# A bias moved from a TensorE pass into the split of a recurrence's result, and the low half of that split moved from GpSimd to VectorE

## What was changed

`bias_row` and its operands are dropped: the 48 matmuls on TensorE, the two broadcasts of bb/(1-lambda) on VectorE, and the two additions to `bcr`, which now holds bc alone. Instead bb/(1-lambda) (`bbc`, one value for each partition and block of 256 columns) is added where the scan's result is split. ScalarE makes `hh` in 8 pieces for each chunk with the constant as the activation's bias; VectorE makes `hl` in 8 pieces of 128x256 as (gS + bbc) - hh; GpSimd no longer has that work. The order on VectorE changes: `h_lo` stands among the pieces of the Wc split, then before `scan(6)`, and in the loop after `mm3_evac`; `z_evac(0, 0)` and `z_evac(0, 1)` move from behind `rhs_clip(6)` to ahead of `rhs_clip(5)`.

```diff
 # GpSimd
                     if i < 2:
-                        e.wait_ge(v_bc, 2)
+                        e.wait_ge(ld_bc, 16)
                         e.wait_ge(v_cl, 2)
...
-                def h_lo(m):
-                    c, h = m // 2, m % 2
-                    e.wait_ge(a_hh, m + 1)
-                    if c >= 2:
-                        e.wait_ge(p_m2, 4 * c - 4)
-                    e.tensor_tensor(hl[c & 1][:, h * 1024:(h + 1) * 1024], gS[:, h * 1024:(h + 1) * 1024],
-                                    hh[c & 1][:, h * 1024:(h + 1) * 1024], OP.subtract).then_inc(g_hl, 1)
...
-                    if s + 2 < NH:
-                        h_lo(s + 2)
 # TensorE
-                def bias_row():
-
-                    e.wait_ge(v_bb, 2)
-                    for h in range(2):
-                        idx = 0
-                        for t, (bt, wt) in enumerate(((qT[0], wch), (qT[1], wch), (qT[0], wcl))):
-                            for kk in range(NDT):
...
-                                ins = e.matmul(ps3[h][:], bt[:, kk * 128:(kk + 1) * 128],
-                                               wt[:, kk * D + h * 512: kk * D + (h + 1) * 512],
-                                               start=(idx == 0), stop=(idx == 23))
-                                idx += 1
-                        ins.then_inc(p_bc, 1)
...
                     if h == 0:
-                        e.wait_ge(a_hh, 2 * c + 2)
+                        e.wait_ge(a_hh, 8 * c + 8)
...
                         if t == 2 and h == 0:
-                            e.wait_ge(g_hl, 2 * c + 2)
+                            e.wait_ge(v_hl, 8 * c + 8)
...
-                    if s == 0:
-                        bias_row()
 # VectorE
+                def h_lo(m):
+                    c, h = m // 2, m % 2
+                    if c >= 2:
+                        e.wait_ge(p_m2, 4 * c - 4)
+                    for j in range(4 * h, 4 * h + 4):
+                        e.wait_ge(a_hh, 8 * c + j + 1)
+                        e.scalar_tensor_tensor(hl[c & 1][:, j * CT:(j + 1) * CT], gS[:, j * CT:(j + 1) * CT],
+                                               bbc[:, j:j + 1], hh[c & 1][:, j * CT:(j + 1) * CT],
+                                               OP.add, OP.subtract).then_inc(v_hl, 1)
...
-                bbb = bbc.unsqueeze(2).broadcast_to([128, NDT, 128])
-                e.tensor_copy(qT[0][:].rearrange("p (k f) -> p k f", k=NDT), bbb).then_inc(v_bb, 1)
-                e.wait_ge(v_bb, 1)
-                e.tensor_tensor(qT[1][:].rearrange("p (k f) -> p k f", k=NDT), bbb,
-                                qT[0][:].rearrange("p (k f) -> p k f", k=NDT), OP.subtract).then_inc(v_bb, 1)
...
                     scan(2 + k)
+                h_lo(0)
                 for k in range(2, NDT):
                     wc_lo(k)
+                h_lo(1)
...
                 rhs_max(2)
-                for h in range(2):
-                    e.wait_ge(p_bc, h + 1)
-                    if h == 0:
-                        e.wait_ge(ld_bc, 16)
-                    e.tensor_tensor(bcr[:, h * 512:(h + 1) * 512], ps3[h][:],
-                                    bcr[:, h * 512:(h + 1) * 512], OP.add).then_inc(v_bc, 1)
...
                 for j in range(4, 8):
                     rhs_max(j)
+                    if j == 6:
+                        z_evac(0, 0)
+                        z_evac(0, 1)
                     rhs_clip(j - 1)
-                z_evac(0, 0)
-                z_evac(0, 1)
                 norm1_t(0)
                 rhs_clip(7)
                 norm1_r(0)
+                h_lo(2)
                 scan(6)
                 absmax(0)
                 scan(7)
                 q_round(0)
+                h_lo(3)
                 z_evac(1, 0)
...
                     mm3_evac(s - 2)
+                    h_lo(s + 2)
                     z_evac(s, 0)
 # ScalarE
-                    e.copy(hh[c & 1][:, h * 1024:(h + 1) * 1024], gS[:, h * 1024:(h + 1) * 1024]).then_inc(a_hh, 1)
+                    for j in range(4 * h, 4 * h + 4):
+                        e.activation(hh[c & 1][:, j * CT:(j + 1) * CT], gS[:, j * CT:(j + 1) * CT], AF.Identity,
+                                     bias=bbc[:, j:j + 1], scale=1.0).then_inc(a_hh, 1)
```

More of the change, by code:

```diff
@@ L115, in build_nc @@
             "g_iota v_id v_set a_lam v_om a_wh v_wl g_wl a_ch v_cl")
-        v_bb, p_bc, v_bc = sems("v_bb p_bc v_bc")
         v_mx, v_cs, a_rA, v_rc, a_rq, p_cs, a_csr = sems("v_mx v_cs a_rA v_rc a_rq p_cs a_csr")
         ld_rT = sems("ld_rT0 ld_rT1")
-        a_xh, g_xl, p_m1, v_scan, a_hh, g_hl = sems("a_xh g_xl p_m1 v_scan a_hh g_hl")
+        a_xh, g_xl, p_m1, v_scan, a_hh, v_hl = sems("a_xh g_xl p_m1 v_scan a_hh v_hl")
         g_xc, g_xb, p_m2, v_z, v_s1, v_t, a_s1, v_r1 = sems("g_xc g_xb p_m2 v_z v_s1 v_t a_s1 v_r1")
@@ L368, in mm2 @@
                         if t == 2 and h == 0:
-                            e.wait_ge(g_hl, 2 * c + 2)
+                            e.wait_ge(v_hl, 8 * c + 8)
                         for kk in range(NDT):
+                            if i == 0 and h == 0 and t == 0:
+                                e.wait_ge(a_ch, kk + 1)
+                            if i == 0 and h == 0 and t == 1:
+                                e.wait_ge(v_cl, kk + 1)
                             ins = e.matmul(ps2[h][:], ht[p][:, kk * CT + to: kk * CT + to + 128],
@@ L448, in scan @@
                     if c:
-                        e.wait_ge(a_hh, 2 * (c - 1) + g // 2 + 1)
-                        e.wait_ge(g_hl, 2 * (c - 1) + g // 2 + 1)
+                        e.wait_ge(a_hh, 8 * (c - 1) + 2 * g + 2)
+                        e.wait_ge(v_hl, 8 * (c - 1) + 2 * g + 2)
                         e.wait_ge(v_scan, 2 * (n - 4) + 2)
@@ L666, in rhs_q @@
                     e.wait_ge(v_rc, j + 1)
-                    if j < 2:
-                        e.wait_ge(p_bc, 2)
-                    else:
+                    if j >= 2:
                         e.wait_ge(ld_rT[j % 2], 16 * (j // 2))
```

## The computation

```python
lam = sigmoid(log_lambda_raw)
x_b = einsum('btd,ed->bte', x, Wb) + bb
values = (1.0 - lam) * x_b
h_all = linear_recurrence(lam, values)          # h[t] = lam * h[t-1] + values[t]
out = einsum('btd,ed->bte', h_all, Wc) + bc
z = layernorm(out + x) * gamma + beta
x = layernorm(x + z)
...
q_lhs = clip(round(x / lhs_scale), -127, 127)   # one scale for each row
q_rhs = clip(round(rhs / rhs_scale), -127, 127) # one scale for each column
x = layernorm(x + (q_lhs @ q_rhs) * lhs_scale * rhs_scale)
```

## Where the time went without the edit

| what | value |
|---|---|
| time, median of 3 runs (lowest to highest) | 1604.64 us (1603.61 to 1605.49) |
| time of the profiled execution | 1604.32 us |
| its span on the slowest core | 1602.4 us |
| spans of the eight cores | 1598.9 to 1602.4 us |
| granted TensorE clock, mean of a core | 0.996 to 0.997 |
| TensorE busy | 1572.1 us (98% of the span) |
| VectorE busy | 1095.1 us (68%) |
| ScalarE busy | 761.4 us (48%) |
| GpSimd busy | 657.1 us (41%) |
| chain that ended last: TensorE's share | 94% |

### Profiler output for the unedited kernel

The page is one execution under the profiler, slowest core; times in us unless marked ns, Lnnn a source line. Parts: engine busy times, 40 slices in busy tenths (PEclk is TensorE's granted clock), DMA queues, the critical chain, the costliest instruction groups (busy, mean ns, idle before and its releaser), DMA issues.

```text
span 1602.4 us, 29314 instructions; the slowest of 8 cores (1598.9 to 1602.4 us)
## 1 busy us (share of the span) xinstructions
PE 1572.1 (98%) x10296; PEld 1009.0 (63%) x10296; DVE 1095.1 (68%) x1664; ACT 761.4 (48%) x1250; POOL 657.1 (41%) x264
## 2 busy tenths in 40 slices
PE   6999999999999999999999999999999999999995
PEld 5666666656656656666666666666566566666652
DVE  6987667667667667666676676676676676676666
ACT  5555444444444444444444444444444444444446
POOL 5454344344443443443443443443444434434330
PEclk9999999999999999999999999999999999999998
DMA  9932222222222132122222222222232221222112
GB/s 283 233 95 88 86 66 80 86 67 80 66 87 80 60 92 78 62 83 83 67 79 87 66 80 85 67 80 74 79 80 62 91 80 60 88 81 64 40 47 73
DMA packets 107505, 135.59 MB, mean 85 GB/s; under 512 B 79712, under 2 KB 79712, under 8 KB 106976
## 3 DMA queue, kind: packets, MB, share of 16 engines
q1 hardware_dynamic: 107072, 133.72, 27.5%
q10 hardware_dynamic: 288, 0.01, 0.0%
HBM read 81.27 MB, written 33.55 MB: 72 GB/s over the span
## 4 chain that ended last, share of the span: by engine, by line
PE 94%; DMA 1%; DVE 1%; ACT 1%; POOL 1%; issue 1%; DVEq 0%; ACTq 0%; POOLq 0%; SPq 0%
PE psa L325 40%; PE psb L371 40%; PE psc L391 13%; DMA XT<-xT 1%; PE psc L343 1%; PE psa L391 0%; POOL xl L255 0%; DVE pool L489 0%; POOL wbl L260 0%; DVE stats L497 0%; POOL hl L284 0%; DMA qT<-qb 0%; ACT pool L702 0%; DVE pool L519 0%; ACT pool L713 0%
## 5 line engine op out<-in xcount | busy, mean ns | idle before, releaser
L284 POOL TENSOR_TENSOR hl<-gS,hh 128x1024 bf16<-128x1024 f32 x64 | 138.2, 2159 | 464.1 <-ACT hh L679 464.1
L255 POOL TENSOR_TENSOR xl<-XT,xh 128x1024 bf16<-128x1024 f32 x64 | 148.3, 2317 | 399.2 <-ACT xh L643 399.2
L465 DVE SCALAR_TENSOR_TENSOR pool<-psb,pool 128x512 f32<-128x512 f32 x128 | 88.2, 691 | 275.5 <-PE psb L371 274.9
L325 PE MATMUL psa<-xh,wbh 128*128 128x256 bf16 x2048 | 246.3, 274 | 12.6 <-ACT wbh L649 10.0
L325 PE MATMUL psa<-xl,wbh 128*128 128x256 bf16 x2048 | 244.5, 273 | 1.3 <-POOL xl L255 1.3
L325 PE MATMUL psa<-xh,wbl 128*128 128x256 bf16 x2048 | 245.8, 273 | 0.0
L371 PE MATMUL psb<-wch,hl 128*128 128x512 bf16 x1024 | 241.9, 379 | 0.0
L371 PE MATMUL psb<-wch,hh 128*128 128x512 bf16 x1024 | 241.9, 379 | 0.0
L371 PE MATMUL psb<-wcl,hh 128*128 128x512 bf16 x1024 | 241.9, 379 | 0.0
L471 DVE SCALAR_TENSOR_TENSOR stats<-stats,small 128x1 f32<-128x1 f32 x192 | 224.5, 1169 | 21.6 <-DVE stats L522 0.8
L325 PEld LDWEIGHTS psa<-xh,wbh 128*128 128x128 bf16 x2048 | 200.9, 98 | 49.8 <-issue 13.0
(11 more groups left out here) (85 smaller groups left out, 1492.4 us busy)
## 6 DMA issues: line engine op xcount, KB each, us to landing
XT<-xT SPq DMA_DIRECT2D x64, 512.0 KB, 4.5
pool<-x SPq DMA_DIRECT2D x64, 512.0 KB, 5.4
y<-pool SPq DMA_DIRECT2D x64, 512.0 KB, 2.7
pool<-wcT SPq DMA_DIRECT2D x4, 1024.0 KB, 11.2
pool<-rhsT SPq DMA_DIRECT2D x7, 512.0 KB, 13.2
pool<-wbT SPq DMA_DIRECT2D x3, 1024.0 KB, 15.5
pool<-wbT SPq DMA_DIRECT2D x2, 512.0 KB, 8.4
qT<-qb SPq DMA_TRANSPOSE x64, 3.0
```

The source lines that it names most:

```text
L255: e.tensor_tensor(xl[c & 1][:, h * 1024:(h + 1) * 1024], XT[m % 2][:], xh[c & 1][:, h * 1024:(h + 1) * 1024], OP.subtract).then_inc(g_xl, 1)
L284: e.tensor_tensor(hl[c & 1][:, h * 1024:(h + 1) * 1024], gS[:, h * 1024:(h + 1) * 1024], hh[c & 1][:, h * 1024:(h + 1) * 1024], OP.subtrac ...
L325: ins = e.matmul(ps1[b][:, jo * CT:(jo + 1) * CT], wt[:, kk * D + j * 128: kk * D + (j + 1) * 128], xt[p][:, kk * CT:(kk + 1) * CT], start ...
L465: e.scalar_tensor_tensor(zh, ps2[h][:], 1.0, zh, OP.mult, OP.add, accum_out=sc(i, f"szn{h}")).then_inc(v_z, 1)
```

## Measured

About level: a run takes 0.39% more time than it did.

The changed kernel takes 1610.8 us (median of its undisturbed runs, 1610.46 to 1610.96 us; in three further runs the cores of one die ran at a lower clock, and those are left out). The ratio to the kernel before is 1.0039, with a 95% interval of 1.0022 to 1.0057: slower by 0.39%, about 6.3 us, where 7 us less was forecast.

What follows compares the result with a forecast made beforehand. TensorE was taken to set the time: 10.36 us of bias row and a 1.32 us wait leave its queue, together 11.7 us, less 4.7 us at the first evacuation, so 7.0 us gained: 1597.6 us, range 1593.3 to 1601.6 us.

Steps and rivals of the forecast that it cites:

- a microsecond less in TensorE's queue is a microsecond won: TensorE, gapless from 41.6 us almost to the end: time taken from its queue is gained if nothing else makes it wait.
- The row's 10.36 us: TensorE's start-up: the bias row, standing from 48.56 to 58.92 us, leaves the queue and gains 10.36 us.
- the wait of 1.32 us for the low half of x: TensorE's start-up: this wait of 1.32 us should go, since GpSimd loses the low half of the split ahead of it.
- The wait before the first evacuation: Second tile's product with Wc: TensorE waits for the first tile's evacuation, taken as 4.7 us of the gain lost.
- the working gave 7 us: First evacuation would end near 75 us, TensorE arrive at 68.1 us and wait 7 us, before the reduction to 4.7 us.
- The loop kept its pace: Loop: four pieces per step, about 1.4 us, fit into VectorE's 4.48 us wait for TensorE before an evacuation.
- 11.7 us taken from TensorE's queue: TensorE's start-up: the bias row's 10.36 us and the 1.32 us wait for the low half of x, together 11.7 us.
- eight pieces at 0.35 us: VectorE ahead of the first evacuation: eight low-half pieces, each half of 512 columns' 0.69 us, add 2.8 us.
- GpSimd disturbs VectorE less without the low half: VectorE's start-up: less disturbance by GpSimd, one of two reasons for taking 4.7 us instead of a 7 us wait.

## Afterwards

### Why the prediction was wrong

**The main cause.** The forecast was 7.0 us faster, and the kernel became 6.3 us slower. The change took 10.36 us out of TensorE's start-up and put the low half of the split into VectorE's, in groups of four pieces of 128x256, where they met GpSimd's additions. A group that takes 1.65 us alone took 7.70 us as the third one, ahead of two scans of the second chunk, beside three instructions of GpSimd (and 5.90 us beside two, on the slowest core). What stood behind them, a scan, the second tile's evacuation and with it ScalarE's copy of the scales, came late, and TensorE waited. With VectorE's order untouched and GpSimd's additions held back until the pieces were made, the same kernel came down from 1.0039 to 0.9997 times the time of the kernel before, and with the low half back on GpSimd to 0.9991 times. So without these meetings the slowdown is gone; they lie in the first 110 us, and the loop took 1464.38 us in both kernels.

**The gain of the row was lost beside it.** The prediction took it that a microsecond less in TensorE's queue is a microsecond won, but for the first evacuation. TensorE's busy queue hid that VectorE had no room: it had been some 1 us ahead of TensorE at the first evacuation. With the row dropped alone, the split left on GpSimd and the evacuation in its old place, the kernel took 1605.5 and 1606.1 us in two runs, no less than before, and TensorE waited 7.9 to 9.7 us for that evacuation. Up to 4.2 us of this VectorE itself stood waiting for ScalarE, and ScalarE for the DMA that transposes quantized rhs; so a part of what the busy queue had hidden seems to lie in that DMA and not in VectorE's work, though no run takes this wait away. Moving the evacuation further ahead, in the changed kernel, removed its wait and left the time at 1.0039 times, since the high half of x, a scan and the copy came late instead.

**What was right.** The row's 10.36 us and the wait of 1.32 us for the low half of x did leave TensorE's queue: the first tile's product began at 47.52 us, 11.4 us sooner on the cores compared. The wait before the first evacuation was put at 4.7 us and measured 4.76 to 6.33 us on seven cores. That match is partly luck: the working gave 7 us, and it was cut to 4.7 us by judgment, with a VectorE that GpSimd disturbs less as one of the two reasons. The loop kept its pace, with the same 4.48 us of VectorE's waiting in it.

**The step that failed: the sum ended at the first evacuation.** The forecast was 11.7 us taken from TensorE's queue less one wait of 4.7 us. It counted eight pieces at 0.35 us and nothing behind them. The third group stands right ahead of a scan, the fourth ahead of the second tile's evacuation; neither was priced. On core 0 that left out 1.39 us for the scan and 4.34 us for the copy. In the mean of the eight cores the first tile's product came 11.3 us sooner and the first evacuation took back 4.8 us, much as forecast; what the sum had at nothing is 0.6 us of waits for the low half (all on core 6), 1.3 us for the scan, 3.6 us for the copy, 3.6 us of slower matmuls and 1.4 us behind the loop. That is 10.5 us, and it turns the gain into a loss of about 4 us (the mean span grew by 4.2 us).

**A reason with the wrong sign at the start.** The prediction said that GpSimd disturbs VectorE less without the low half. Over the kernel that is so (VectorE's busy time fell from 1095.1 to 1055.7 us in spite of the new work). At the start it is not: the additions of the first tile lost the wait for the bias row and moved from 60.1 to 48.6 us, and those of the third tile, no longer behind GpSimd's low half, moved from 94.9 to 89.9 us and ran exactly when the third group did. The Trainium skill's page "SBUF — State Buffer", section "Who interferes with whom", says that a VectorE instruction with two SBUF inputs contends with a GpSimd instruction that reads SBUF, and that the one that issues first holds the shared ports for its whole length. This case agrees: the 7.70 us are close to the 7.01 us of the three GpSimd instructions, and with the low half made as one subtraction of 128x1024, VectorE's instruction began first and took 1.22 us, and GpSimd's took 2.65 us instead of 2.13. That kernel ran at 1.0001 times.

**A term that was not there: TensorE after a wait.** The windows of core 6 of the changed kernel, in us: the stretch, its length, busy time and count of TensorE's matmuls and weight loads, of VectorE, ScalarE and GpSimd, then TensorE's granted clock as a share of full speed, the DMA share and GB/s:

```profile
55.60:59.10 3.50, 3.43 (x9) 1.26 (x10) 3.29 (x6) 0.49 (x1) 0.00 (x0) 0.50 1.02 265
59.10:61.40 2.30, 2.30 (x9) 0.91 (x8) 1.95 (x5) 1.80 (x2) 0.00 (x0) 0.73 0.95 321
61.50:64.00 2.50, 2.50 (x13) 1.10 (x12) 2.29 (x5) 0.51 (x2) 0.00 (x0) 1.00 0.66 262
77.30:79.00 1.70, 1.69 (x8) 0.79 (x9) 1.70 (x4) 1.21 (x2) 0.00 (x0) 1.00 0.51 101
```

Behind the wait of 4.53 us the granted clock was 0.50, the lower of its two levels (1.2 of 2.4 GHz), then 0.73 in the mean of the next 2.3 us, then full again; two groups took 3.57 and 2.55 us instead of 1.89. Behind the wait of 1.79 us it stayed at 1.00. On core 0 the clock was 0.60 and 0.56 right behind the waits of 4.76 and 4.34 us, which cost 1.73 and 2.57 us more in this way, so 4.3 us that the sum lacked. The length of a wait does not settle it alone: on core 4 of the kernel with the low half as one subtraction, the clock stayed at 1.00 behind a wait of 3.86 us, and on core 6 of the changed kernel it was 0.69 behind one of 3.05 us.

**Left open.** From the last four quantized products to the end a core takes 32.2 to 33.1 us before the change and 33.3 to 34.7 us after it. The low half on VectorE is not needed for this: the part took 33.1 to 34.8 us with the low half back on GpSimd, and 33.0 to 34.8 us with the row dropped alone. What makes it longer without the row stays open. And no run shows what the row is worth once nothing else is late; the best of these kernels, with the low half on GpSimd, was at 0.9991 times, an interval that still touches 1.

### What to carry to other kernels

An engine that is busy without a gap hides how late the others are: before counting on what leaves its queue, read the slack at every point where it takes something from another engine, up to the steady state, and not at the first such point alone. Work moved to VectorE is priced with its neighbours: four small pieces beside a run of GpSimd instructions can each wait for a whole one, so fewer and longer instructions, or holding the other engine back, are worth more than the pieces' own time suggests (either gave back 6 to 7 us here, where four pieces by themselves take 1.65 us). A new wait on TensorE can cost more than itself: behind waits of 4.3 to 4.8 us the matmuls ran at a lower clock for a while and took 1.7 to 2.6 us longer, behind one of 1.8 us they did not.

### What the runs showed of the hardware that was not expected

The 128x1 instructions on VectorE that prepare the normalizations' biases took 1169 ns in the mean before and 645 ns after; with GpSimd's low half gone they, and the last addition of each tile (1849 to 1225 ns), met GpSimd less often. These two groups gave back 100.6 and 39.9 us of VectorE's time over the kernel, more than the 117.3 us of the new pieces. None of it shows in the time, since TensorE sets the pace of the loop.

```profile
L471 DVE SCALAR_TENSOR_TENSOR stats<-stats,small 128x1 f32<-128x1 f32 x192 | 224.5, 1169 | 21.6 <-DVE stats L522 0.8 <-DVE stats L478 0.5
L519 DVE SCALAR_TENSOR_TENSOR pool<-pool 128x1024 f32<-128x1024 f32 x64 | 118.3, 1849 | 11.5 <-DVE pool L515 11.5
```

```profile
L454 DVE SCALAR_TENSOR_TENSOR stats<-stats,small 128x1 f32<-128x1 f32 x192 | 123.9, 645 | 21.6 <-DVE stats L461 0.5 <-DVE stats L475 0.5 <-DVE stats L505 0.3
L440 DVE SCALAR_TENSOR_TENSOR hl<-gS,small,hh 128x256 bf16<-128x256 f32 x256 | 117.3, 520 | 0.9 <-issue 0.9
...
L502 DVE SCALAR_TENSOR_TENSOR pool<-pool 128x1024 f32<-128x1024 f32 x64 | 78.4, 1225 | 11.9 <-DVE pool L498 11.9
```

These are groups by line, of the kernel before (core 1) and then of the changed kernel (core 6): busy us, mean ns of one, idle time before and its releasers. That the instructions met GpSimd less often is read from GpSimd's busy time, which fell from 657.1 to 458.2 us; the meetings were not counted.
